# GpSimd builds 7 of the 19 destination weight tiles in the window stage of a graph attention layer

### What does this kernel compute?

```python
def _L1_gnn_ref(node_emb, edge_emb, W_att_w, W_att_b, edge_list):
    ...
    seg = jnp.concatenate([edge_list[:, 0], edge_list[:, 1]])
    raw = s_node[seg] + jnp.concatenate([s_edge, s_edge]) + b
    score = jax.nn.leaky_relu(raw, negative_slope=0.2)
    m = jax.ops.segment_max(score, seg, num_segments=n_nodes)
    ex = jnp.exp(score - m[seg])
    denom = jax.ops.segment_sum(ex, seg, num_segments=n_nodes)
    att = ex / denom_safe[seg]
    ee2 = jnp.concatenate([edge_emb, edge_emb], axis=0)
    agg = jax.ops.segment_sum(att[:, None] * ee2, seg, num_segments=n_nodes)
    out = jax.nn.gelu(agg, approximate=False)
    ...

def reference(x, src, dst, edge_attr_128, L1_gnn_W_att_w, L1_gnn_W_att_b):
    x = _layernorm(x + _L0_gnn_ref(x, edge_index), axis=-1)
    x = _layernorm(x + _L1_gnn_ref(x, edge_attr_128, ...), axis=-1)
    return x
```

### Which lines change?

GpSimd, which ran nothing in this stage, gets its own loop and makes the last 7 destination tiles of each window with the same operation as VectorE, which makes the first 12. It begins once the exponentials of the window are there and TensorE has finished the window before. TensorE waits for a new semaphore for those tiles, and VectorE waits for it before it overwrites the destination places that GpSimd reads. TensorE also does 10 instead of 11 destination tiles ahead of the second look-up.

```diff
--- before.py
+++ after.py
@@ -1583,9 +1583,10 @@
         W, CAP = s.W, s.CAP
         CP = CAP + CAP % 2
         BY_ACT = CAP
-        BY_DVE = 2 * CAP - BY_ACT
+        BY_POOL = CAP * 2 // 5
+        BY_DVE = 2 * CAP - BY_ACT - BY_POOL
         EARLY = min(6, BY_ACT - 1)
-        MIDDLE_TILES = min(11, BY_DVE - 1)
+        MIDDLE_TILES = min(10, BY_DVE - 1)
         DST, SRC_ = 0, 1
         sums, totals = v["z01"], v["total"]
         rows = [[sb(f"w_rows_d{b}", [P, CAP, ROW], FP32) for b in range(3)],
@@ -1619,6 +1620,7 @@
         hots, scored, reduced, flat, tabled, ready, weighed, begun = (
             sem("wi_hots"), sem("wi_scored"), sem("wi_reduced"), sem("wi_flat"), sem("wi_tabled"), sem("wi_ready"),
             sem("wi_weighed"), sem("wi_begun"))
+        by_pool, begun_p = sem("wi_by_pool"), sem("wi_begun_p")
         by_act, by_dve, used_act, multiplied, copied = (
             sem("wi_by_act"), sem("wi_by_dve"), sem("wi_used_act"), sem("wi_multiplied"), sem("wi_copied"))
         listed = k["list"][1].rearrange("(w p q) f -> w p (q f)", p=P, q=CAP)
@@ -1699,6 +1701,8 @@
                     now, now16 = place[n][a.ring(len(place[n]))], place16[n][a.ring(len(place16[n]))]
                     eng.wait_ge(loaded[n][a.ring(len(rows[n]))], 16 * (a.visit(len(rows[n])) + 1))
                     eng.wait_ge(by_dve, BY_DVE * (a.j + 5 - len(place[n])))
+                    if n == DST:
+                        eng.wait_ge(by_pool, BY_POOL * (a.j + 1))
                     own = Chain(eng, own_p[n])
                     own.n = a.j
                     own.link(eng.tensor_scalar(now[:, 0:CAP], r[:, :, DST1 + n], k["first_node"][:, bass.ds(a.j, 1)],
@@ -1751,7 +1755,7 @@
 
                     eng.wait_ge(weighed, a.j + 1)
                     eng.wait_ge(multiplied, 4 + a.j)
-                    for t in range(BY_ACT, 2 * CAP):
+                    for t in range(BY_ACT, BY_ACT + BY_DVE):
                         n, q = (SRC_, t) if t < CAP else (DST, t - CAP)
                         eng.tensor_scalar(weights[:, t, :], c["row"][:, :],
                                           place[n][a.ring(len(place[n]))][:, q:q + 1],
@@ -1804,6 +1808,22 @@
             with eng.Else():
                 eng.drain()
 
+        @block.gpsimd
+        def _(eng):
+            with eng.If(by_window(eng)):
+                eng.sem_inc(by_pool, 2 * BY_POOL)
+
+                def weigh(a):
+                    eng.wait_ge(weighed, a.j + 1)
+                    eng.wait_ge(multiplied, 4 + a.j)
+                    eng.sem_inc(begun_p, 1)
+                    for t in range(BY_ACT + BY_DVE, 2 * CAP):
+                        eng.tensor_scalar(weights[:, t, :], c["row"][:, :], place[DST][a.ring(2)][:, t - CAP:t - CAP + 1],
+                                          weight[a.ring(2)][:, t:t + 1], ALU.is_equal, ALU.mult).then_inc(by_pool, 1)
+                cycles(eng, 0, W, weigh)
+            with eng.Else():
+                eng.drain()
+
         @block.scalar
         def _(eng):
             with eng.If(by_window(eng)):
@@ -1880,8 +1900,10 @@
                             eng.wait_ge(copied, a.j + 1)
                         if t < BY_ACT:
                             eng.wait_ge(by_act, BY_ACT * (a.j + 3) + t + 1)
+                        elif t < BY_ACT + BY_DVE:
+                            eng.wait_ge(by_dve, BY_DVE * (a.j + 4) + t - BY_ACT + 1)
                         else:
-                            eng.wait_ge(by_dve, BY_DVE * (a.j + 4) + t - BY_ACT + 1)
+                            eng.wait_ge(by_pool, BY_POOL * (a.j + 1) + t - BY_ACT - BY_DVE + 1 + BY_POOL)
                         n, q = (SRC_, t) if t < CAP else (DST, t - CAP)
                         m = eng.matmul(ps_sum[a.ring(2)][:, 0:P + 1], weights[:, t, :],
                                        rows[n][a.ring(len(rows[n]))][:, q, 0:P + 1], start=t == 0, stop=t == 2 * CAP - 1)
```

### What does the profiler show before the change?

One profiled execution on the slowest core, in us unless ns is written; L12 is line 12 of the kernel. 1 busy time (PEld: TensorE's weight loads), 2 busy tenths in 40 slices (PEclk: granted clock), 3 DMA queues, 4 the chain that ended last, 5 costly groups with the idle time before them and its releaser, 6 DMA issues. The chain is left out here.

```text
span 3997.6 us, 88206 instructions
## 1 busy us (share of the span) xinstructions
PE 3474.5 (87%) x32107; PEld 3154.7 (79%) x32107; DVE 2295.1 (57%) x5111; ACT 1221.8 (31%) x3451; POOL 1183.5 (30%) x940
## 2 busy tenths in 40 slices
PE   2189997999999999999999999999996188888892
PEld 2178886888888888888888888888886188888882
DVE  8588885885443434434343343322323698989997
ACT  7378882000000000000000000000000277777781
POOL 0300000004676666666567676400400000000000
PEclk9999998999999999999999999999998599999996
DMA  3056556457788787878778787644442366667771
GB/s 110 9 211 249 245 245 269 148 165 208 231 274 251 245 255 240 271 218 269 248 234 255 236 273 240 230 154 152 166 147 88 117 254 261 254 259 256 264 265 33
DMA packets 233764, 849.34 MB, mean 212 GB/s; under 512 B 81855, under 2 KB 104435, under 8 KB 208440
## 3 DMA queue, kind: packets, MB, share of 16 engines
q1 hardware_dynamic: 156228, 727.97, 52.6%
q0 software_dynamic: 69984, 58.40, 5.4%
q10 hardware_dynamic: 7307, 59.78, 4.8%
HBM read 609.63 MB, written 236.42 MB: 212 GB/s over the span
## 5 line engine op out<-in xcount | busy, mean ns | idle before, releaser
L1101 PE MATMUL z_ps<-v_pieces,space 128*128 128x256 f16 x21609 | 2376.4, 274 | 61.2 <-DMA space<-adjacency 38.5
L1101 PEld LDWEIGHTS z_ps<-v_pieces,space 128*128 128x128 fp8e4 x21609 | 2120.6, 98 | 317.0 <-issue 64.9
L1017 POOL DMA_INDIRECT edge_list_src<-stage,place x850 | 1085.5, 1277 | 821.3 <-issue 821.3
L1122 ACT ACTIVATE z_part<-z_ps,k_keep 128x128 f32<-128x128 f32 x441 | 158.8, 367 | 2284.8 <-PE z_ps L1101 1800.0
L1157 DVE SCALAR_TENSOR_TENSOR v_z<-z_ps,k_keep,z_part 128x128 f32 (+1 forms) x441 | 154.6, 351 | 1198.6 <-ACT z_part L1122 1196.1
L732 ACT ACTIVATE a_matrix<-a_ps 128x784 fp8e4<-128x784 f32 x392 | 323.0, 825 | 66.1 <-PE a_ps L692 40.4
L703 PE MATMUL a_psz<-v_pieces,a_matrix 128*128 128x256 f16 x2401 | 324.1, 272 | 9.2 <-issue 7.5
L1886 PE MATMUL w_ps_sum<-w_rows_s,w_weights 128*128 128x129 f32 x1862 | 275.6, 307 | 43.2 <-ACT w_weights L1825 43.2
L1886 PEld LDWEIGHTS w_ps_sum<-w_rows_s,w_weights 128*128 128x128 f32 x1862 | 267.0, 207 | 50.9 <-issue 40.4
L1817 ACT ACTIVATE w_scores<-w_hot,w_lifted 128x128 f32<-128x128 bf16 x931 | 285.0, 521 | 10.2 <-DVE w_hot L1714 5.9
L1825 ACT ACTIVATE w_weights<-w_hot,w_weight 128x128 f32<-128x128 bf16 x931 | 277.4, 387 | 7.0 <-issue 5.4
(11 more groups left out here) (290 smaller groups left out, 2054.9 us busy)
## 6 DMA issues: line engine op xcount, KB each, us to landing
space<-adjacency SPq DMA_DIRECT2D x441, 784.0 KB, 10.8
edge_list_src<-zeros SPq DMA_DIRECT2D x49, 1263.5 KB, 6.0
w_rows_s<-edge_list_src SPq DMA_DIRECT2D x49, 1263.5 KB, 7.2
w_rows_d<-edge_list_dst SPq DMA_DIRECT2D x49, 1263.5 KB, 10.0
edge_list_dst<-stage ACTq DMA_DIRECT2D x36, 1163.8 KB
stage<-in_edge_attr_dram SPq DMA_DIRECT2D x36, 1120.0 KB
adjacency<-a_matrix SPq DMA_DIRECT2D x49, 784.0 KB
w_turned_s<-places_src SPq DMA_DIRECT2D x49, 640.0 KB, 5.9
```

Of the source, the lines that this page charges most:

```text
L1017: eng.indirect_dma_start(k["list"][1], bass.IndirectOffsetOnAxis(ap=place[b][:, e:e + 1], axis=0), stage[b][:, e, :], None).then_inc(scatt ...
L1101: m = eng.matmul(out, matrix[b][:, w, :], pieces[par][:, w, :], start=w == 0, stop=w == W - 1)
L1122: eng.activation(part[b][:, :], psum[b][:, P:2 * P], ACT.Copy, scale=k["keep"][:, bass.ds(j, 1)]).then_inc(scaled, 1)
```

### What were the times without the change?

| what | value |
|---|---|
| time, median of 3 (lowest to highest) | 3998.44 us (3993.78 to 3999.21) |
| the profiled execution's own time / its span | 3999.4 / 3997.6 us |
| busy over the span: PE, DVE, ACT, POOL | 87%, 57%, 31%, 30% |
| window stage, 3182 to 3914 us: PE busy | 633.36 of 732 us |
| same stretch: DVE busy | 675.59 us |
| same stretch: ACT busy | 567.05 us |
| same stretch: POOL busy | 0.00 us |
| same stretch: granted PE clock, DMA share | 0.92, 0.69 |

### What happened to the run time?

Faster: a run takes 0.84% less time than it did.

The changed kernel took 3963.33 us, median of 4 runs (3961.82 to 3968.47), against 3998.82 us: a ratio of 0.9916, 95% interval 0.9899 to 0.9933, or 35.5 us less.

The account below looks back on a forecast made before the run. VectorE was taken to bound the window stage, with TensorE and the row loads close behind; rounds of 15.0 us become 13.7, 1.3 us saved 49 times is 64 us, giving 3935 us, between 3912 and 3972.

Parts of the forecast that it names:

- the size of the saving: Window stage: new round of 13.7 us, so 1.3 us saved, 49 times, is 64 us.
- the chain that it let set the new round: TensorE's last destination tiles, then loads of edge rows, destination rows landing in 10.0 us; meets VectorE's chains at 13.7 us.
- VectorE bounds the stage, and all that it loses is on its chain: Window stage: VectorE's rounds, 15.0 us apart, run almost without a gap; all 90 us removed lie on its chain.
- The removed term: VectorE's destination tiles: 7 of 19 taken away, 1.83 us a round, 90 us in all.
- A share would be lost because the destination rows come late: Loads issued after TensorE's last tiles land 10.0 us later, too late for VectorE in a round of 13.2 us.
- TensorE's slow last tiles: TensorE's sum of the last destination tiles: granted clock 0.53, so this part is long and delays the next loads.
- GpSimd off the path: GpSimd's 7 tiles take some 3.3 us a round, needed only after the second look-up, so off the path.
- The strongest way to be slower: GpSimd over 2 us a tile, or VectorE stretched as much: round of 16 us, 4048 us; slower given 0.09.
- Contention: VectorE held up by a shared way to memory while GpSimd runs: a few tenths of a microsecond a round, inside 13.7.

### Why the time fell by 35 us where 64 were forecast

The time, 3963.3 us, lies inside the forecast's range of 3912 to 3972 us, 9 us below its top. The forecast had the size of the saving, 64 us, nearly twice too large, and the chain that it let set the new round is not the one that did. That the range held owes something to its width.

The main cause, as measured: VectorE got 83 us of work less, and about a third of that came back as a wait for a DMA loop that was nearly as long as the old round. VectorE names the destination places of a window; they are stored, spread again from DRAM, and behind that spread, in the same queue, stand the loads of the next rows, which land some 10 us later and which the next naming needs. The loop takes 14.0 us, the old round 14.7 us in the median (15.01 in the mean). The median round of the changed kernel is 14.02 us, where VectorE's own work would let it run at 13.3, the median that was reached once these waits were gone. With the destination rows loaded a round earlier VectorE's wait for them went from 32.1 to 1.2 us and the kernel took 3946.4 us; with the source rows issued ahead of the spread too and GpSimd started early it took 3927.9 us at a median round of 13.28 us.

Point by point:

- VectorE bounds the stage, and all that it loses is on its chain: right for the kernel before; after the change another chain took over. The removed term was a little large. 19 tiles took 4.89 us from the start of the first to the next instruction, 12 take 3.19, so 1.70 us a round and not 1.83. Of the 0.13 us, 0.11 are GpSimd's presence: with GpSimd making nothing the 12 tiles took 3.08 us.
- A share would be lost because the destination rows come late: right, and the largest term. Its size and the link that gates the loads were wrong. The forecast let the loads wait for TensorE's last destination tiles, drawn out by a granted clock of 0.53, and put the round at 13.7 us. In the changed kernel SyncE waits for TensorE ahead of a load for 0.5 us in all (7.2 us in 11 of 49 windows before); it waits for the stored places ahead of the spread, 65.7 us in 49 windows (50.5 us before), and the loads stand behind. The round was 14.34 us in the mean, 14.2 without the one start of GpSimd. The round of the kernel before from which the forecast took the clock is one of those in which TensorE did gate the loads: its last destination tiles end at 3508.88, and the source rows, 1.39 us behind the spread instead of the usual 0.60, are issued at 3509.05. In the next round the same 16 matmuls took 2.03 us and not 3.67:

```profile
3505.21 3.67 PE L1886 MATMUL w_ps_sum<-w_rows_d,w_weights 128*128 128x129 f32 x16
...
3507.66 0.35 SPq L1654 DMA_DIRECT2D w_turned_d<-places_dst  x1
3509.05 0.35 SPq L1635 DMA_DIRECT2D w_rows_s<-edge_list_src  x1
...
3520.15 2.03 PE L1886 MATMUL w_ps_sum<-w_rows_d,w_weights 128*128 128x129 f32 x16
```

  One round was read as if it stood for all.
- TensorE's slow last tiles: the stretch did not stay slow in the changed kernel. The windows view of it in one round of the changed kernel (stretch, its length, busy time of TensorE, its weight loads, VectorE, ScalarE, GpSimd, then granted clock, DMA share, GB/s):

```profile
3515.00:3517.40 2.40, 2.34 (x22) 2.15 (x21) 1.64 (x6) 1.04 (x4) 0.00 (x0) 1.00 0.63 243
```

  The clock there is 1.00, the full 2.4 GHz, where the same stretch of the kernel before, 3505.3 to 3508.9 us, had 0.53, near 1.2 GHz. Ahead of that one TensorE had stood idle for 1.0 us waiting for VectorE's look-up tile; this wait was 50.9 us in all before and is 0.3 us now. Its wait for ScalarE's weights grew meanwhile, from 43.2 to 80.8 us. Over 3220 to 3820 us the mean clock went from 0.92 to 0.96, and with the loads freed to 0.98. TensorE's part of the forecast chain thus shrank, which only makes the loop through the spread the longer of the two.
- GpSimd off the path: right, by less than was thought. A tile takes 888 ns in the mean and not the 460 of the estimate, which was worked out from an iota of 232 ns, another operation. Seven tiles take 6.2 us and not 3.3; in the round from 3502 to 3516 us they end at 3510.9 and are read after 3515. The 2 us a tile above which the forecast had the kernel slower were never near.
- Unforeseen: GpSimd's first tile started 13 us after the exponentials began, and VectorE waited 6.8 us for it once. One such instruction run before the data were there took the wait away and the kernel to 3955.9 us. The trace has a MODIFY_POOL_CONFIG on GpSimd at 3185.9, the first of 8, 12.5 us ahead of that tile. "GPSIMD Engine Reference" of the Trainium skill, section Instruction dispatch, says that the first call to a freshly loaded kernel pays a code load of approximately 6 us with no instruction in the profile; here the gap is twice that, and no run tells what else is in it.
- The strongest way to be slower, GpSimd over 2 us a tile or VectorE stretched as much: it did not happen, and with the 7 tiles made by nobody the kernel took 3963.0 us (3956.0 to 3966.3), the same as with GpSimd making them within some 5 us. Contention is real (0.11 us a round) but hidden behind the wait for rows.

In sums over 48 rounds, us: 1.70 x 48 = 82 removed from VectorE; 0.75 x 48 = 36 back between the one-hots and the naming of destination places, of which 6.8 are GpSimd's first start; some 10 back in small stretches of 0.02 to 0.08 us a round, not traced further. That leaves 36, where the rounds measured 32.4 less; another 5.2 us of the 37.6 by which the span fell lie outside the rounds. What the earlier loads give without the change is small: in the kernel before they took 6 us off, a ratio of 0.9988 (0.9978 to 0.9998).

What stays open: the 3927.9 us are 70 below the kernel before and not 83, with every wait for rows gone past the first rounds. Some 5 us of the 13 are a new wait for the spread, which lands later behind the source rows; the rest lies in small stretches, and no run separates them. Nor was the source load ahead of the spread run without the other two edits.

### What carries over to other kernels?

When work is taken from the engine that bounds a software-pipelined round, walk the other closed loops of the round through the DMA queues, store, read back, load, landing, first naming, and compare their lengths with the new round; here one of 14.0 us stood right behind a median round of 14.7. A load that stands behind a transfer which itself waits for a store inherits that wait; a buffer more, or another place in the queue, breaks the loop, but what is moved behind the loads then lands later (4.4 to 9.4 us here), and moving both loads cost 148 us. An idle engine with slow instructions is worth using where its results are read late; run one instruction of its kind ahead of time. And look at more than one round before a slow clock or a wait goes into the sum: the one read here was not the usual one.

### What did the hardware show that I had not expected?

- The place in one queue set the landing of a transfer of 640 KB: 4.4 us ahead of the two loads of rows, 9.4 us behind them, and 7.0 us behind one. "DMA: Bandwidth & Descriptors" of the Trainium skill, section Queues, rings and completion order, says that on each engine descriptors are consumed in ring order, and the runs agree.
- A compare and multiply of 128x128 float32 with two per-lane operands takes 342 ns on VectorE, 257 ns there from one start to the next, and 888 ns in the mean on GpSimd. The mean mixes two cases (shortest, median, longest in ns):

```profile
L1821 POOL TENSOR_SCALAR w_weights<-c_row,w_place_d,w_weight x343: 781/795/1431, 3198.4 to 3877.7; 128x128 f32<-128x128 f32 x172
```

  The 42 tiles during which VectorE ran an instruction of its look-up tiles (0.88 us, bfloat16) took 1.42 us in the mean, the other 301 took 0.82. Beside GpSimd VectorE's own tiles were 267 ns apart in the mean and not 257.
- Over 3220 to 3820 us TensorE's granted clock rose from 0.92 to 0.96 with the change, where its waits for the look-up tile fell from 50.9 to 0.3 us, and to 0.98 with the loads freed; in the run with both loads ahead of the spread, where TensorE waited 121.1 us for the look-up tile in these 600 us, it was 0.84.
